# Redoing the beginning of a linear-attention kernel: two images loaded at once, the high half of x taken from x itself, the maximum over partitions on TensorE

## The chip, the cores and the metric

The kernel runs on one core of one Trainium2 chip. The metric is device time in microseconds for one launch, the median of several runs. PE is TensorE, DVE is VectorE, ACT is ScalarE, POOL is GpSimd and SP is SyncE, which here only issues transfers. The trace comes from one profiled execution, and its times count from the first instruction.

## The reference

For 16 images x of 256 channels by 4096 positions, all in float32:

```python
xn = group_norm(x, 32 groups)                      # no affine part
q, k, v = w_qkv @ xn; q = relu(q); k = relu(k)
kv  = k^T @ [v, 1]                                 # a 256 x 257 matrix per image
out = (q @ kv)[:, :-1] / ((q @ kv)[:, -1:] + 1e-5)
y   = batch_norm(w_proj @ out)                     # given mean, variance, gamma, beta
result = x + y
```

## The kernel before

**Tiling.** An image is 8 chunks of 512 positions (NCH = 8), with 256 channels as 2 halves of 128 partitions, so there are 128 chunks. A chunk g has two units, u = 2g and 2g+1, of 256 positions. Every product keeps float32 accuracy by splitting its operands into a high and a low float16 part and adding three matmuls (high by high, high by low, low by high).

**Slots.** All engines run through the same written-out order of slots s = 0, 1, 2, ..., and each slot has two halves, i = 0 and i = 1. In half u = 2s+i PE does these blocks, one after the other: the keys of unit u (lines 663 to 665, 12 matmuls); the sums of unit u-1, keys times transposed x (lines 682 to 684, 12 matmuls); from slot 10 on the queries of unit u-20 (lines 700 to 702, 12 matmuls); from slot 12 on one output block (lines 717 to 719, 6 matmuls of double width); and in slots 10, 18, 26, ... a product (lines 732 to 734). So slots 0 to 9 hold two blocks a half, slots 10 and 11 three, and the others four. An image ends at slots 8, 16, 24, ..., which this document calls boundary slots: there the sums are scaled into `bx` (lines 369 and 375 on ACT, 568 to 580 on DVE), transposed into `by`, and used two slots later.

**What feeds PE.** For chunk g, DVE takes statistics (`channel_stats`, line 488), and after 8 chunks `group_stats` gives mean and deviation (3 stages, one for each half, begun at i = 1 of slot 5 of an image). POOL normalises x into `xn` (line 300), ACT rounds `xn` to the high part (`split_hi`, line 333), and POOL subtracts to get the low part (`split_lo`, line 305). The keys wait for `s_xlo`, and SP's DMA transpose of the chunk (`turn_x`) too. In slot s ACT and POOL prepare chunk s+1.

**The loop between ACT and DVE.** In each half ACT does, in this order: `q_hi` of the last unit (line 358), `k_hi` (line 339), something more, and `q_relu` (line 349). The something more is `split_hi(s+1)` where i = 0, in a boundary slot also `sums_out` and `queries_weights`, and `add_bias(s-2)` where i = 1 (line 343, the constant of the batch norm added to x in place). DVE does `denominators` (lines 544 and 547), `finish` (line 563), `k_lo` (line 539), `q_lo` (line 553), and where i = 1 the statistics of chunk s+10. `q_hi` waits for the reciprocal of `denominators`, which waits for the `q_relu` of the half before; PE's sums of unit u wait for `k_lo(u)`.

**Queues.** SP issues w_qkv and 11 chunks of x first, and then in slot s: a store, `turn_q`, `turn_x(s+1)`, in boundary slots `turn_between`, and the load of chunk s+11. The ring of x has 24 chunks. PE's units of keys and of queries have two PSUM banks each, so each engine may run about one half ahead of the next.

**Once only.** At the start the weights are scaled, transposed and split, the projection product is formed on PE, and small vectors are computed (`vectors`, lines 471 to 482, in slot 0 on DVE). POOL's `partition_all_reduce` (line 291) gives the largest scale over the partitions.

Of the kernel before, what the change touches and what calls it, by code (L numbers as in the profile page):

```python
# [7 lines left out]
ALU = mybir.AluOpType  # L8
# [3 lines left out]
P = 128  # L12
# [4 lines left out]
TINY = 1e-30  # L17


def attention_program(nc, x, w_qkv, w_proj, gamma, beta, bn_mean, bn_var, out):  # L20
# [22 lines left out]
    LOADS = 8  # L43

# [17 lines left out]
    with ctx:  # L62
# [19 lines left out]
        pv = late[:, 12 * C:14 * C].rearrange("p (h c) -> p h c", h=H)  # L82

# [44 lines left out]
        gneg = sb("gneg", [P, 2, H])  # L128
        grstd = sb("grstd", [P, 2, H])
# [21 lines left out]
        s_w3 = sem("s_w3")  # L151
# [4 lines left out]
        s_wmax = sem("s_wmax")  # L156
        s_wabs = sem("s_wabs")
# [50 lines left out]

        block = ctx.enter_context(nc.Block())

        @block.sync
        def _(sp):
# [20 lines left out]
            def turn_x(g):  # L233
                sp.wait_ge(s_xlo, g + 1)
# [28 lines left out]
            sp.dma_start(w3[:, :, :], wqkv_d).then_inc(s_w3, 16)  # L263
            for g in range(LEAD):
# [19 lines left out]
        @block.gpsimd  # L284
        def _(pool):
            nc.gpsimd.memset(ident[:, :], 0.0).then_inc(s_id, 1)
            pool.wait_ge(s_id, 1)
            nc.gpsimd.affine_select(out=ident[:, :], in_=ident[:, :], compare_op=ALU.not_equal, fill=1.0,
                                    base=0, pattern=[[-1, P]], channel_multiplier=1).then_inc(s_id, 1)
            pool.wait_ge(s_rrm, 1)  # L290
            nc.gpsimd.partition_all_reduce(rall[:, :], rrm[:, :], P, bass.bass_isa.ReduceOp.max
                                           ).then_inc(s_rall, 1)

            def normalise(g):
                b = g // NCH
                pool.wait_ge(s_norm, b + 1)
                if g:
                    pool.wait_ge(s_xlo, g)
                for h in range(H):
                    nc.gpsimd.tensor_scalar(xn[:, h, :], xs[:, g % XR, h, :], gneg[:, b % 2, h:h + 1],  # L300
                                            grstd[:, b % 2, h:h + 1], ALU.add, ALU.mult).then_inc(s_xn, 1)

            def split_lo(g):
                pool.wait_ge(s_xhi, g + 1)
                nc.gpsimd.tensor_tensor(xsp[:, g % SR, 1], xn[:, :, :], xsp[:, g % SR, 0], ALU.subtract  # L305
                                        ).then_inc(s_xlo, 1)

            for g in range(NC):
                normalise(g)
                split_lo(g)  # L310

        @block.scalar
        def _(act):
            A = nc.scalar
            act.dma_start(wp[:, :, :], wproj_d).then_inc(s_wp, 16)
# [3 lines left out]
            for n, dst in enumerate((wkh, wpt)):  # L319
                act.wait_ge(s_wt, n + 1)  # L320
                A.copy(dst[:, :, :], ps_two(4 + n)).then_inc(s_wthi, 1)
            act.wait_ge(s_bnv, 1)
            A.activation(bs[:, 1, :], bs[:, 0, :], ACT.Sqrt).then_inc(s_bnsqrt, 1)

# [16 lines left out]
            def add_bias(g):  # L341
                for h in range(H):
                    A.activation(xs[:, g % XR, h, :], xs[:, g % XR, h, :], ACT.Identity,  # L343
                                 bias=obias[:, h:h + 1], scale=1.0).then_inc(s_xb, 1)
# [39 lines left out]
            split_hi(0)  # L384
            for s in range(NC + OLAG):
                for i in range(2):
# [26 lines left out]
        def _(dve):  # L413
# [11 lines left out]
            def weights_scale():  # L425

                def largest():
                    dve.wait_ge(s_w3, 16)
                    for h in range(H):
                        V.tensor_reduce(rmax[:, :, h], w3[:, h, 0:2 * C].rearrange("p (j i) -> p j i", j=2),  # L430
                                        AX, ALU.max, apply_absolute_value=True).then_inc(s_wmax, 1)

                def floored():
                    dve.wait_ge(s_wmax, H)
                    V.tensor_scalar_max(rmax[:, :, :], rmax[:, :, :], TINY).then_inc(s_wmax, 1)

                def inverted():
                    dve.wait_ge(s_wmax, H + 1)
                    V.reciprocal(rinv[:, :, :], rmax[:, :, :]).then_inc(s_wmax, 1)
                    V.tensor_tensor(rr[:, :], rmax[:, 0, :], rmax[:, 1, :], ALU.mult).then_inc(s_wmax, 1)  # L440

                def scaled():
                    dve.wait_ge(s_wmax, H + 3)
                    for j, dst in ((1, wnk), (0, wnq)):
                        for h in range(H):
                            V.tensor_scalar(dst[:, h, :], w3[:, h, j * C:(j + 1) * C], rinv[:, j, h:h + 1],
                                            None, ALU.mult).then_inc(s_wabs, 1)
                    V.tensor_reduce(rrm[:, :], rr[:, :], AX, ALU.max).then_inc(s_rrm, 1)

                return largest, floored, inverted, scaled  # L450
# [18 lines left out]
            def vectors():  # L469
# [7 lines left out]
                step(V.tensor_tensor(oscale[:, :], oscale[:, :], pmax[:, :], ALU.mult))  # L477
                dve.wait_ge(s_rall, 1)
                step(V.tensor_scalar_max(rallc[:, :], rall[:, :], TINY))
# [10 lines left out]
            STAT_STEPS = 17  # L490

            def group_stats(b):
# [101 lines left out]
            between = list(weights_scale())  # L594
            between.pop(0)()
            for g in range(NCH):
                channel_stats(g)
                if between:
                    between.pop(0)()
                if g == NCH // 2:  # L600
                    batch_variance()
                if g == NCH // 2 + 1:
                    keys_weights()
            for stage in group_stats(0):
                stage()
            projection()
            stages = []
            for s in range(HALVES // 2 + 1):
                for i in range(2):
# [11 lines left out]
                    if s == 0 and i == 0:  # L621
                        vectors()
                        channel_stats(NCH)
                        projection_lo()
                    if s == 0 and i == 1:
                        channel_stats(NCH + 1)
# [5 lines left out]
                    if i == 1 and s + LEAD - 1 < NC:  # L632
# [7 lines left out]
        def _(pe):  # L640
# [11 lines left out]
            def keys(u):  # L652
                g, i = divmod(u, 2)
                if i == 0:
                    pe.wait_ge(s_xlo, g + 1)
# [86 lines left out]
            pe.wait_ge(s_wthi, 2)  # L742
            for h in range(H):
# [6 lines left out]
            for s in range(HALVES // 2 + 1):  # L750
                for i in range(2):
# [44 lines left out]
```

## Time and profile before

| | before |
|---|---|
| median of 3 runs | 1424.74 us (1422.83 to 1425.78) |
| the profiled execution | 1423.89 us, of which the span is 1422.1 us |
| mean granted TensorE clock | 0.997 |
| PE, busy share | 97% |
| DVE, ACT, POOL, busy share | 70%, 62%, 33% |
| DMA queue of SP, share of 16 engines | 87.8% |

The span is what the trace covers; 1.8 us of the device time lie around it. The matmuls overlap, so a busy share of 97% counts overlapping pieces once and says that PE seldom stands still.

### The profile page before, as it was taken

How to read it: one execution, taken by the hardware profiler on the slowest of the kernel's cores; microseconds unless marked ns; L12 is line 12 of the kernel's file. 1: busy time of each engine (PE TensorE's matmuls, PEld its weight loads, DVE VectorE, ACT ScalarE, POOL GpSimd, SP SyncE). 2: the span in 40 equal slices, each digit the busy share in tenths (PEclk: the TensorE clock that was granted, in tenths of full speed). 3: DMA queues.
4: the chain of work that ended last, by engine and by line, in shares of the span. 5: the costliest groups of instructions: out<-in, count | busy, mean ns of one | idle time of the engine just before them, and what ended most of it. 6: DMA issues, size and time to landing. Idle time of an engine off the chain costs nothing.

```text
span 1422.1 us, 29272 instructions
## 1 busy us (share of the span) xinstructions
PE 1377.9 (97%) x10964; PEld 1071.7 (75%) x10964; DVE 992.0 (70%) x2242; ACT 885.9 (62%) x2278; POOL 473.3 (33%) x391
## 2 busy tenths in 40 slices
PE   3889999999999999999999999999999999999998
PEld 2778777777777777777777777777777777777764
DVE  5557867677686776867677686776867677675476
ACT  2456666656666666666656666666666656666664
POOL 2553333324333333333324333333333324333100
PEclk9999999999999999999999999999999999999999
DMA  6788998989999898998989888998998989876678
GB/s 207 148 175 182 208 204 198 211 199 204 205 200 214 192 222 194 207 209 195 213 199 212 202 195 213 185 228 195 208 211 193 213 195 218 197 161 146 139 169 202
DMA packets 637181, 279.80 MB, mean 197 GB/s; under 512 B 570992, under 2 KB 571248, under 8 KB 637040
## 3 DMA queue, kind: packets, MB, share of 16 engines
q1 hardware_dynamic: 635680, 277.66, 87.8%
q8 instruction: 87, 1.43, 0.4%
q10 hardware_dynamic: 1360, 0.27, 0.1%
q14 instruction: 54, 0.44, 0.1%
HBM read 68.16 MB, written 67.11 MB: 95 GB/s over the span
## 4 chain that ended last, share of the span: by engine, by line
PE 86%; ACT 1%; DVE 1%; issue 0%; ACTq 0%; DVEq 0%
PE ps L700 7%; PE ps L702 7%; PE ps L701 7%; PE ps L717 7%; PE ps L719 7%; PE ps L718 7%; PE ps L682 7%; PE ps L683 7%; PE ps L684 7%; PE ps L663 7%; PE ps L665 7%; PE ps L664 7%; PE ps L732 0%; PE ps L733 0%; PE ps L734 0%; ACT ps L349 0%
## 5 line engine op out<-in xcount | busy, mean ns | idle before, releaser
L305 POOL TENSOR_TENSOR xsp<-xn,xsp 128x1024 f16<-128x1024 f32 x128 | 272.1, 2126 | 719.2 <-ACT xsp L333 719.2
L358 ACT ACTIVATE late<-ps,rden 128x256 f16<-128x256 f32 x512 | 214.5, 470 | 258.1 <-DVE rden L547 258.1
L539 DVE SCALAR_TENSOR_TENSOR klo<-ps,khi 128x512 f16<-128x512 f32 x256 | 177.0, 691 | 245.7 <-ACT khi L339 245.3
L663 PE MATMUL ps<-wkh,xsp 128*128 128x256 f16 x1024 | 280.5, 274 | 12.1 <-POOL xsp L305 12.1
L682 PE MATMUL ps<-xt,khi 128*128 128x258 f16 x1024 | 280.8, 274 | 8.0 <-DVE klo L539 5.7
L684 PE MATMUL ps<-xt,klo 128*128 128x258 f16 x1024 | 281.8, 275 | 0.0
L700 PE MATMUL ps<-by,xsp 128*128 128x256 f16 x1024 | 278.8, 272 | 2.7 <-DVE late L553 2.7
L664 PE MATMUL ps<-wkl,xsp 128*128 128x256 f16 x1024 | 280.5, 274 | 0.0
L665 PE MATMUL ps<-wkh,xsp 128*128 128x256 f16 x1024 | 280.4, 274 | 0.0
L683 PE MATMUL ps<-xt,khi 128*128 128x256 f16 x1024 | 279.7, 273 | 0.0
L702 PE MATMUL ps<-by,xsp 128*128 128x256 f16 x1024 | 279.1, 273 | 0.0
L701 PE MATMUL ps<-by,xsp 128*128 128x256 f16 x1024 | 279.0, 272 | 0.0
L349 ACT ACTIVATE ps<-ps 128x256 f32<-128x256 f32 x512 | 192.1, 375 | 125.1 <-PE ps L702 125.1
L300 POOL TENSOR_SCALAR xn<-xs,gneg,grstd 128x512 f32<-128x512 f32 x256 | 200.1, 791 | 129.2 <-DVEq L533 109.4
L553 DVE SCALAR_TENSOR_TENSOR late<-ps,rden,late 128x256 f16<-128x256 f32 x512 | 222.0, 475 | 7.0 <-ACT late L358 7.0
L339 ACT ACTIVATE khi<-ps 128x512 f16<-128x512 f32 x256 | 152.8, 597 | 72.3 <-PE ps L665 70.5
L563 DVE SCALAR_TENSOR_TENSOR xs<-ps,oscale,xs 128x512 f32<-128x512 f32 x256 | 191.7, 749 | 3.7 <-PE ps L719 3.7
L544 DVE TENSOR_SCALAR lifted<-den,deps 128x2 f32<-128x2 f32 x256 | 100.4, 392 | 119.0 <-ACT ps L349 116.3
L717 PE MATMUL ps<-late,mt 128*128 128x512 f16 x480 | 181.9, 379 | 0.0
L718 PE MATMUL ps<-late,mt 128*128 128x512 f16 x480 | 181.9, 379 | 0.0
L719 PE MATMUL ps<-late,mt 128*128 128x512 f16 x480 | 181.9, 379 | 0.0
L343 ACT ACTIVATE xs<-xs,obias 128x512 f32<-128x512 f32 x256 | 170.4, 720 | 0.0
(101 smaller groups left out, 1808.9 us busy)
## 6 DMA issues: line engine op xcount, KB each, us to landing
xs<-in_x SPq DMA_DIRECT2D x128, 512.0 KB, 4.5
out<-xs SPq DMA_DIRECT2D x127, 512.0 KB, 3.2
xt<-xsp SPq DMA_TRANSPOSE x128, 4.9
late<-late SPq DMA_TRANSPOSE x120, 4.6
late<-in_L_conv_w_qkv SPq DMA_DIRECT2D x1, 768.0 KB, 5.3
out<-xs SPq DMA_DIRECT2D x2, 256.0 KB, 3.0
late<-in_L_conv_w_proj ACTq DMA_DIRECT2D x1, 256.0 KB, 5.5
by<-bx SPq DMA_TRANSPOSE x16, 4.9
```

What stands on the lines that cost most here:

```text
L663: T.matmul(k_out, x_hi[:, h, at], wkh[:, h, :], start=(h == 0), stop=False)
L664: T.matmul(k_out, x_hi[:, h, at], wkl[:, h, :], start=False, stop=False)
L665: last = T.matmul(k_out, x_lo[:, h, at], wkh[:, h, :], start=False, stop=(h == H - 1))
L682: T.matmul(ps_sum(h), kh, ones, start=(first and n == 0), stop=False)
L683: T.matmul(ps_sum(h)[:, :, 0:P], kh, lo, start=False, stop=False)
L684: last = T.matmul(ps_sum(h), kl, ones, start=False, stop=(final and n == 1))
L700: T.matmul(q_out, x_hi[:, h, at], wq[:, 0, h, :], start=(h == 0), stop=False)
L701: T.matmul(q_out, x_hi[:, h, at], wq[:, 1, h, :], start=False, stop=False)
L702: last = T.matmul(q_out, x_lo[:, h, at], wq[:, 0, h, :], start=False, stop=(h == H - 1))
L717: T.matmul(ps[:, 6 + i, :], mt[:, b % 2, h, 0, at], q_high, start=(h == 0), stop=False)
L718: T.matmul(ps[:, 6 + i, :], mt[:, b % 2, h, 0, at], q_low, start=False, stop=False)
L719: last = T.matmul(ps[:, 6 + i, :], mt[:, b % 2, h, 1, at], q_high, start=False, stop=(h == H - 1))
```

## The change

Five things are edited.

1. **Loads.** w_qkv comes in three parts of 256 KB. SP's order becomes: the part for the keys, the 8 chunks of image 0, w_proj, the parts for v and q, and the 8 chunks of image 1 (EARLY = 16). From slot 5 on, chunk s+11 is loaded as before.
2. **High half from x.** `split_hi` no longer reads `xn`: it is two activations from x, of 128x512 each, with scale `grstd` and bias `gshift` = gneg x grstd, which is one new step of DVE in `group_stats`. ACT so runs beside POOL's `normalise`. In ACT's order `split_hi(s+1)` now stands behind `sums_out` and `queries_weights`.
3. **Chunk 0 in two halves,** so that the keys of unit 0 need only half a chunk.
4. **Bias later and in bunches.** `add_bias` must not change x before both parts are taken from it. It starts in slot 10, at most two chunks a slot, and none in slots 7 and 0 of an image. The list `bias_at` that the code builds: slots 10 to 14 and 17 to 21 two chunks each, slot 22 one; then 25, 26, 33, 34, 41, 42, ... two each and the other allowed slots one; at the end two in slot 129 and one in slot 130.
5. **Setup.** The keys' weights are scaled first (`keys_scale`), the queries' in slot 1 (`queries_scale`). The maximum over partitions is a PE transpose of a broadcast column in slot 2 and a DVE reduction in slot 4 (`attention_scales`). `vectors` moves from slot 0 to slot 3. Statistics of chunks 8 to 10 come before slot 0, those of chunk 11+s in slots 0 to 4.

```diff
+            sp.dma_start(w3[:, :, part(1)], wqkv_d[:, :, part(1)]).then_inc(s_wk, 16)
+            for g in range(NCH):
+                load(g)
+            sp.dma_start(wp[:, :, :], wproj_d).then_inc(s_wp, 16)
+            sp.dma_start(w3[:, :, part(2)], wqkv_d[:, :, part(2)]).then_inc(s_wv, 16)
+            sp.dma_start(w3[:, :, part(0)], wqkv_d[:, :, part(0)]).then_inc(s_wq, 16)
+            for g in range(NCH, EARLY):
                 load(g)
...
-                if i == 0 and s + LEAD < NC:
+                if i == 0 and EARLY <= s + LEAD < NC:
                     load(s + LEAD)
...
-            pool.wait_ge(s_rrm, 1)
-            nc.gpsimd.partition_all_reduce(rall[:, :], rrm[:, :], P, bass.bass_isa.ReduceOp.max
-                                           ).then_inc(s_rall, 1)
...
-            def split_hi(g):
-                act.wait_ge(s_xn, H * (g + 1))
+            def split_hi(g, i=1, at=slice(0, CH)):
+                b = g // NCH
+                act.wait_ge(s_norm, b + 1)
                 if g >= SR:
                     act.wait_ge(s_q, 2 * (g - SR + 1))
-                A.copy(xsp[:, g % SR, 0], xn[:, :, :]).then_inc(s_xhi, 1)
+                for h in range(H):
+                    last = A.activation(xsp[:, g % SR, 0, h, at], xs[:, g % XR, h, at], ACT.Identity,
+                                        bias=gshift[:, b % 2, h:h + 1], scale=grstd[:, b % 2, h:h + 1])
+                last.then_inc(s_xhi, 1)
...
                     if u < 2 * NC:
                         k_hi(u)
-                    if i == 0 and s + 1 < NC:
-                        split_hi(s + 1)
                     if s and s % NCH == 0 and s <= NC and i == 0:
                         sums_out(s // NCH - 1)
                         queries_weights(s // NCH - 1)
+                    if i == 0 and s + 1 < NC:
+                        split_hi(s + 1)
...
-                    if i == 1 and 0 <= s - 2 < NC:
-                        if s == 2:
+                    if i == 1:
+                        if s == BIASES:
                             act.wait_ge(s_consts, 1)
-                        add_bias(s - 2)
+                        for g in bias_at.get(s, ()):
+                            add_bias(g)
...
+                    step(V.tensor_tensor(gshift[:, b % 2, :], gneg[:, b % 2, :], grstd[:, b % 2, :], ALU.mult))
...
                     if s == 0 and i == 0:
-                        vectors()
-                        channel_stats(NCH)
                         projection_lo()
-                    if s == 0 and i == 1:
-                        channel_stats(NCH + 1)
+                    if s == 1 and i == 0:
+                        queries_scale()
+                    if s == 3 and i == 0:
+                        vectors()
+                    if s == 4 and i == 0:
+                        attention_scales()
+                    if s < 5 and i == 1:
+                        channel_stats(NCH + 3 + s)
...
+                    if s == 2 and i == 0:
+                        pe.wait_ge(s_rrm, 1)
+                        T.transpose(ps[:, 6, 0:P], wide[:, :], ident[:, :]).then_inc(s_rall, 1)
```

## Rows read from the trace of the kernel before

**Rows 1.** Waits of PE, 0 to 160 us: total us, times, longest.

```profile
PE ps L663 <- POOL xsp L305: 12.1, 2, 9.9
PE ps L682 <- DVE klo L539: 5.7, 2, 3.6
```

**Rows 2.** Stretches: length, busy per engine, clock, DMA share, GB/s.

```profile
4.00:20.00 16.00, 5.71 (x16) 4.10 (x16) 12.37 (x28) 3.94 (x5) 0.38 (x1) 1.00 1.02 359
24.00:26.00 2.00, 0.00 (x0) 0.00 (x0) 1.65 (x7) 0.00 (x0) 1.05 (x2) 1.00 0.00 0
240.00:320.00 80.00, 80.00 (x645) 62.50 (x644) 57.45 (x131) 51.99 (x134) 25.89 (x21) 1.00 0.91 208
```

**Rows 3.** Timeline, 18 to 28 us: start, duration, engine, line, operation.

```profile
18.20 2.47 DVE L488 BATCH_NORM_STATS2 bst<-xs 128x6 f32<-128x512 f32 x4
...
24.95 1.53 POOL L300 TENSOR_SCALAR xn<-xs,gneg,grstd 128x512 f32<-128x512 f32 x2 [10.37 <-DVEq L533]
...
26.51 1.04 ACT L333 CAST xsp<-xn 128x1024 f16<-128x1024 f32 x1 [2.72 <-POOL xn L300]
...
27.64 2.12 POOL L305 TENSOR_TENSOR xsp<-xn,xsp 128x1024 f16<-128x1024 f32 x1 [1.16 <-ACT xsp L333]
```

**Rows 4.** PE's timeline, slot 10: keys 20, sums 19 begin.

```profile
98.12 0.28 PE L663 MATMUL ps<-wkh,xsp 128*128 128x256 f16 x1
...
99.44 0.27 PE L682 MATMUL ps<-xt,khi 128*128 128x258 f16 x1
```

**Rows 5.** Timeline at 34 us, POOL and DVE together.

```profile
34.27 2.13 POOL L305 TENSOR_TENSOR xsp<-xn,xsp 128x1024 f16<-128x1024 f32 x1 [2.81 <-ACT xsp L333]
34.27 2.13 DVE L773 TENSOR_TENSOR bs<-bs 128x2 f32<-128x2 f32 x1
```

**Rows 6.** DMA issues of the page: count, median us to landing.

```profile
xt<-xsp SPq DMA_TRANSPOSE x128, 4.9
```

**Rows 7.** ACT's timeline, slots 10 and 11.

```profile
106.06 0.59 ACT L339 ACTIVATE khi<-ps 128x512 f16<-128x512 f32 x1
106.54 1.34 ACT L343 ACTIVATE xs<-xs,obias 128x512 f32<-128x512 f32 x2
107.77 0.38 ACT L349 ACTIVATE ps<-ps 128x256 f32<-128x256 f32 x1
...
110.45 0.60 ACT L339 ACTIVATE khi<-ps 128x512 f16<-128x512 f32 x1
110.93 1.05 ACT L333 CAST xsp<-xn 128x1024 f16<-128x1024 f32 x1
111.86 0.39 ACT L349 ACTIVATE ps<-ps 128x256 f32<-128x256 f32 x1
...
115.18 0.60 ACT L339 ACTIVATE khi<-ps 128x512 f16<-128x512 f32 x1
```

**Rows 8.** ACT's timeline, slot 69 (i = 1) to boundary slot 72.

```profile
729.85 0.60 ACT L339 ACTIVATE khi<-ps 128x512 f16<-128x512 f32 x1 [0.41 <-PE ps L665]
...
735.69 0.60 ACT L339 ACTIVATE khi<-ps 128x512 f16<-128x512 f32 x1
...
741.91 0.60 ACT L339 ACTIVATE khi<-ps 128x512 f16<-128x512 f32 x1
...
747.40 0.60 ACT L339 ACTIVATE khi<-ps 128x512 f16<-128x512 f32 x1
...
756.50 0.60 ACT L339 ACTIVATE khi<-ps 128x512 f16<-128x512 f32 x1
...
758.96 0.84 ACT L369 ACTIVATE bx<-ps,rks 128x256 f16<-128x256 f32 x2 [0.92 <-issue]
...
763.32 0.60 ACT L339 ACTIVATE khi<-ps 128x512 f16<-128x512 f32 x1
```

**Rows 9.** DVE's timeline in the same boundary slot.

```profile
758.79 1.46 DVE L571 TENSOR_TENSOR ksr<-ksum,rho 128x2 f32<-128x2 f32 x1
```

**Rows 10.** PE's timeline there: the sums of the boundary slot's second unit begin.

```profile
766.35 0.27 PE L682 MATMUL ps<-xt,khi 128*128 128x258 f16 x1
```

More of the change, by code:

```diff
@@ L43, in attention_program @@
     LOADS = 8
+    EARLY = 2 * NCH
+    BIASES = NCH + 2
+    bias_at = {}
+    for slot in range(BIASES, NC + 4):
+        due = sum(len(chunks) for chunks in bias_at.values())
+        if slot % NCH not in (0, NCH - 1):
+            bias_at[slot] = range(due, min(due + 2, slot - 1, NC))
+    assert sum(len(chunks) for chunks in bias_at.values()) == NC
     LAST_SUMS = 2 * (NC + QLAG - NCH)
@@ L82, in attention_program @@
         pv = late[:, 12 * C:14 * C].rearrange("p (h c) -> p h c", h=H)
+        wide = late[:, 14 * C:14 * C + P]
         den = sb("den", [P, 2, 2])
@@ L128, in attention_program @@
         gneg = sb("gneg", [P, 2, H])
+        gshift = sb("gshift", [P, 2, H])
         grstd = sb("grstd", [P, 2, H])
@@ L149, in ps_two @@
             return ps[:, bank, :].rearrange("p (g c) -> p g c", g=H)
-        s_w3 = sem("s_w3")
+        s_wk = sem("s_wk")
+        s_wv = sem("s_wv")
+        s_wq = sem("s_wq")
         s_wp = sem("s_wp")
@@ L156, in attention_program @@
         s_wmax = sem("s_wmax")
+        s_qmax = sem("s_qmax")
         s_wabs = sem("s_wabs")
@@ L207, in attention_program, with split_count @@
         SMALL_LOADS = 4
+        def split_count(g, i=1):
+            return 1 + i if g == 0 else g + 2
         block = ctx.enter_context(nc.Block())
@@ L233, in turn_x @@
             def turn_x(g):
-                sp.wait_ge(s_xlo, g + 1)
+                sp.wait_ge(s_xlo, split_count(g))
                 if g >= 2:
@@ L261, in turn_between, with part @@
                                        ).then_inc(s_by, 16)
-            sp.dma_start(w3[:, :, :], wqkv_d).then_inc(s_w3, 16)
-            for g in range(LEAD):
+            def part(j):
+                return slice(j * C, (j + 1) * C)
+            sp.dma_start(w3[:, :, part(1)], wqkv_d[:, :, part(1)]).then_inc(s_wk, 16)
[5 more added lines that the diff above has]
+            for g in range(NCH, EARLY):
                 load(g)
@@ L289, in _, with normalise @@
                                     base=0, pattern=[[-1, P]], channel_multiplier=1).then_inc(s_id, 1)
-            pool.wait_ge(s_rrm, 1)
-            nc.gpsimd.partition_all_reduce(rall[:, :], rrm[:, :], P, bass.bass_isa.ReduceOp.max
-                                           ).then_inc(s_rall, 1)
-            def normalise(g):
+            def normalise(g, at=slice(0, CH)):
                 b = g // NCH
@@ L297, in normalise, with split_lo @@
                 if g:
-                    pool.wait_ge(s_xlo, g)
+                    pool.wait_ge(s_xlo, split_count(g - 1))
                 for h in range(H):
-                    nc.gpsimd.tensor_scalar(xn[:, h, :], xs[:, g % XR, h, :], gneg[:, b % 2, h:h + 1],
+                    nc.gpsimd.tensor_scalar(xn[:, h, at], xs[:, g % XR, h, at], gneg[:, b % 2, h:h + 1],
                                             grstd[:, b % 2, h:h + 1], ALU.add, ALU.mult).then_inc(s_xn, 1)
[L303 to L308, printed above, removed]
+            def split_lo(g, i=1, at=slice(0, CH)):
+                pool.wait_ge(s_xn, H * split_count(g, i))
+                pool.wait_ge(s_xhi, split_count(g, i))
+                nc.gpsimd.tensor_tensor(xsp[:, g % SR, 1, :, at], xn[:, :, at], xsp[:, g % SR, 0, :, at],
+                                        ALU.subtract).then_inc(s_xlo, 1)
+            for i in range(2):
+                half = slice(i * CH // 2, (i + 1) * CH // 2)
+                normalise(0, half)
+                split_lo(0, i, half)
+            for g in range(1, NC):
                 normalise(g)
@@ L314, in _ @@
             A = nc.scalar
-            act.dma_start(wp[:, :, :], wproj_d).then_inc(s_wp, 16)
             for n, v in enumerate((gamma, beta, bn_mean, bn_var)):
@@ L318, in _ @@
                               allow_slow_non_contiguous=True).then_inc(s_w, 16)
-            for n, dst in enumerate((wkh, wpt)):
-                act.wait_ge(s_wt, n + 1)
-                A.copy(dst[:, :, :], ps_two(4 + n)).then_inc(s_wthi, 1)
+            act.wait_ge(s_wt, 1)
+            A.copy(wkh[:, :, :], ps_two(4)).then_inc(s_wthi, 1)
             act.wait_ge(s_bnv, 1)
             A.activation(bs[:, 1, :], bs[:, 0, :], ACT.Sqrt).then_inc(s_bnsqrt, 1)
+            act.wait_ge(s_wt, 2)
+            A.copy(wpt[:, :, :], ps_two(5)).then_inc(s_wthi, 1)
             def group_std(b):
@@ L341, in add_bias @@
             def add_bias(g):
+                act.wait_ge(s_xlo, split_count(g))
+                act.wait_ge(s_xhi, split_count(g))
                 for h in range(H):
@@ L383, in _ @@
             group_std(0)
-            split_hi(0)
+            for i in range(2):
+                split_hi(0, i, slice(i * CH // 2, (i + 1) * CH // 2))
             for s in range(NC + OLAG):
@@ L423, in _ @@
                 V.memset(xt[:, n].rearrange("p l h n c -> p (l h n) c")[:, :, P:P1], 1.0).then_inc(s_ones, 1)
[L425 to L450, printed above, removed]
@@ new lines, in keys_scale @@
+            def keys_scale():
+                dve.wait_ge(s_wk, 16)
+                V.tensor_reduce(rmax[:, 1, :], w3[:, :, C:2 * C], AX, ALU.max, apply_absolute_value=True
+                                ).then_inc(s_wmax, 1)
+                dve.wait_ge(s_wmax, 1)
+                V.tensor_scalar_max(rmax[:, 1, :], rmax[:, 1, :], TINY).then_inc(s_wmax, 1)
+                dve.wait_ge(s_wmax, 2)
+                V.reciprocal(rinv[:, 1, :], rmax[:, 1, :]).then_inc(s_wmax, 1)
+                dve.wait_ge(s_wmax, 3)
+                for h in range(H):
+                    V.tensor_scalar(wnk[:, h, :], w3[:, h, C:2 * C], rinv[:, 1, h:h + 1], None, ALU.mult
+                                    ).then_inc(s_wabs, 1)
@@ new lines, in queries_scale @@
+            def queries_scale():
+                dve.wait_ge(s_wq, 16)
+                V.tensor_reduce(rmax[:, 0, :], w3[:, :, 0:C], AX, ALU.max, apply_absolute_value=True
+                                ).then_inc(s_qmax, 1)
+                dve.wait_ge(s_qmax, 1)
+                V.tensor_scalar_max(rmax[:, 0, :], rmax[:, 0, :], TINY).then_inc(s_qmax, 1)
+                dve.wait_ge(s_qmax, 2)
+                V.reciprocal(rinv[:, 0, :], rmax[:, 0, :]).then_inc(s_qmax, 1)
+                V.tensor_tensor(rr[:, :], rmax[:, 0, :], rmax[:, 1, :], ALU.mult).then_inc(s_qmax, 1)
+                dve.wait_ge(s_qmax, 4)
+                V.tensor_reduce(rrm[:, :], rr[:, :], AX, ALU.max).then_inc(s_qmax, 1)
+                dve.wait_ge(s_qmax, 5)
+                V.tensor_copy(wide[:, :], rrm[:, 0:1].to_broadcast([P, P])).then_inc(s_rrm, 1)
+                for h in range(H):
+                    V.tensor_scalar(wnq[:, h, :], w3[:, h, 0:C], rinv[:, 0, h:h + 1], None, ALU.mult
+                                    ).then_inc(s_wabs, 1)
@@ L477, in vectors, with attention_scales @@
                 step(V.tensor_tensor(oscale[:, :], oscale[:, :], pmax[:, :], ALU.mult))
+            def attention_scales():
                 dve.wait_ge(s_rall, 1)
+                step(V.tensor_reduce(rall[:, :], ps[:, 6, 0:P], AX, ALU.max))
                 step(V.tensor_scalar_max(rallc[:, :], rall[:, :], TINY))
@@ L488, in channel_stats @@
                     V.bn_stats(bst[:, h, g % NCH, :], xs[:, g % XR, h, :]).then_inc(s_bst, 1)
-            STAT_STEPS = 17
+            STAT_STEPS = 18
             def group_stats(b):
@@ L592, in projection_lo @@
                                        ).then_inc(s_pvlo, 1)
-            between = list(weights_scale())
-            between.pop(0)()
+            keys_scale()
             for g in range(NCH):
                 channel_stats(g)
-                if between:
-                    between.pop(0)()
-                if g == NCH // 2:
+                if g == 1:
+                    keys_weights()
+                if g == 3:
                     batch_variance()
-                if g == NCH // 2 + 1:
-                    keys_weights()
             for stage in group_stats(0):
@@ L606, in _ @@
             projection()
+            for g in range(NCH, NCH + 3):
+                channel_stats(g)
             stages = []
@@ L621, in _ @@
                     if s == 0 and i == 0:
+                        projection_lo()
+                    if s == 1 and i == 0:
+                        queries_scale()
+                    if s == 3 and i == 0:
                         vectors()
-                        channel_stats(NCH)
-                        projection_lo()
-                    if s == 0 and i == 1:
-                        channel_stats(NCH + 1)
+                    if s == 4 and i == 0:
+                        attention_scales()
+                    if s < 5 and i == 1:
+                        channel_stats(NCH + 3 + s)
                     if s and s % NCH == 0 and s <= NC and i == 0:
@@ L631, in _ @@
                         product_lo(s // NCH - 1)
-                    if i == 1 and s + LEAD - 1 < NC:
+                    if i == 1 and EARLY <= s + LEAD - 1 < NC:
                         channel_stats(s + LEAD - 1)
@@ L653, in keys @@
                 g, i = divmod(u, 2)
-                if i == 0:
-                    pe.wait_ge(s_xlo, g + 1)
+                if i == 0 or g == 0:
+                    pe.wait_ge(s_xlo, split_count(g, i))
                 if u >= 2:
@@ L742, in _ @@
             pe.wait_ge(s_wthi, 2)
+            pe.wait_ge(s_wv, 16)
             for h in range(H):
```

## The prediction

> **What bounds the kernel now.** I read the stretches first: between 240 and 320 us PE is busy 80.00 of 80 us at full clock [rows 2], so from there to the end time passes only as PE works. In slot 10 a block of PE takes 99.44 - 98.12 = 1.31 us [rows 4], a full half 4 x 1.31 = 5.24 us. Then I read PE's waits: all its large ones lie in the first 90 us, 9.9 of 12.1 us before the first keys, the rest of them at chunk 8, and 5.7 us for `klo` [rows 1]. From the first keys (27.64 + 2.12, about 29.9 us [rows 3]) to slot 10 (98.12) PE has 20 key blocks, 19 of sums and one transpose, 52 us at full clock, in 68 us: 16 us are lost there. So before slot 10 some 46 us aren't PE's work for the units, and any gain must come from these.
>
> The third reading is the one I rest the sign on: how far is ACT behind PE? In the steady part PE never waits, but ACT does not always wait for PE either. Six halves before a boundary `k_hi` has just waited for PE (the first row of [rows 8]); after that its starts are 5.84, 6.22, 5.49, then 9.10 for two halves, and 6.82 us apart [rows 8], 33.47 us, while PE's pace is 6 x 5.24 = 31.44. ACT falls behind, and PE doesn't stop because it needs `k_hi` of a unit only when its sums begin: `k_hi` at 763.32, its sums at 766.35 [rows 8, 10]. `k_hi` and `k_lo` take 1.37 us to there, so 766.35 - 1.37 - 763.32 = 1.66 us are left at the tightest point of each image. The change spends time exactly there.
>
> **The beginning.** (a) 512 KB of weights no longer lie ahead of x, and DVE no longer has the queries' weights between its statistics. The DMA moves 359 GB/s here [rows 2]; the keys' part and image 0 are 4.46 MB, of which some 0.5 are moved by 4 us, so the last lands near 15 to 16 us and its statistics end at 17.3 instead of 20.67 [rows 3]. With 0.2 for `gshift`, the norm is ready at 21.7 instead of 24.9. (b) From there to the first keys were 4.95 us: 1.53 normalise, 1.04 cast, 2.12 subtraction and hand-overs [rows 3]. Half a chunk with ACT beside POOL is 0.85 + 1.06 + 0.2 = 2.1. First keys near 23.9 instead of 29.9, 6.0 earlier. (c) The 16 loads and the weights, 9.4 MB, last until about 29 us at that rate, where the DMA used to stand idle [rows 2]. The transpose of chunk 0, ready at 26, comes behind them: its sums start near 32, not 29.7. (d) The wait for `klo` in slots 0 and 1 (part of the 5.7 us [rows 1]) goes with `vectors`. From 32.0 the first sums take 1.9 (an estimate: PE has just stood still and starts slower), then four blocks of 1.31 follow, so the keys of slot 2 begin at 39.2. The POOL reduction over partitions that goes was hidden: POOL sat idle 10.37 us before its first normalise [rows 3].
>
> (e) From there on a slot is at least 5.25 us (4 blocks). `split_hi` is now 2 x 0.615 = 1.23 us instead of 0.93 (ACT's starts 106.54 to 107.77 and 110.93 to 111.86 [rows 7]; the bias activation has the same shape and also a per-partition operand). After `k_hi` the subtraction ends 0.3 later, and the transpose of 4.9 us [rows 6] hangs on it: 5.5 us a slot, 8 slots to slot 10, 44.0. The loads that leave slots 0 to 4 only make room in SP's queue. (f) The moved DVE work: `queries_scale` about 2.3 us (9 instructions), `vectors` 2.1 (10 steps of 0.2), `attention_scales` 1.1. Behind i = 0 `k_lo` there is 3.2 us of cover, but a small DVE operation that starts beside POOL's subtraction lasts until this ends: 2.13 and 2.13 us from 34.27 [rows 5]. That leaves 1.2, 1.0 and 0.3 us uncovered, 0.3 for the transpose on PE, 0.5 for the group stage of slot 6: 3.3. Without such a meeting it is 0.3, with two meetings each 7. (g) Chunk 8 waits for the second norm, 1.8 us (before 2.2 of the 12.1 [rows 1]); `k_hi` of slot 7's second unit is queued behind this split, but its sums come later still. (h) Boundary slot 8: `split_hi(9)` now waits for PE's sums, 1.31, the scaling, 0.7, `sums_out` and `queries_weights`, 1.6, before its own 1.23 and POOL's 2.12: PE's next key block starts 7.15 us behind the last instead of 4: +3.0. Slot 10 begins at 39.2 + 44.0 + 3.3 + 1.8 + 3.0 = 91.3 instead of 98.1: **gain 6.8 us** (3 to 10).
>
> **Slots 10 to 16, where the ACT-DVE loop is the longer one.** `k_hi` to `k_hi` was 4.39 (i = 1) and 4.73 us (i = 0) [rows 7], against 3.93 of PE in slots 10 and 11. In i = 0 it is 0.48 + cast + POOL's 2.12, behind which `denominators` queue as in [rows 5], + 1.0 for reciprocal and `q_hi`; with the longer split 5.03. In i = 1 a second bias pair adds 1.23, of which 0.6 lies beside DVE's statistics: 5.04 (up to 5.6). Chained on from 106.06 + 0.3 [rows 7], `k_hi` of unit 23 comes at 116.4 and its sums at 117.8 instead of 116.55: 1.25 us of stall. With the group stages in slots 13 and 14 (their halves 5.84, 6.52, 5.69) the next comes to 2.7 in all, and boundary slot 16, treated as below, to **4.1** (0 to 6).
>
> **Each later boundary (slots 24 to 112, 12 of them; at 120 DVE has no statistics left, at 128 no split).** I chain the new halves from 729.85 [rows 8]: 5.84 as before; 6.22 + 0.3 (split); 5.49 + 0.2 (`gshift`); 9.10 + 0.3 for both halves of slot 71 (the bias that is missing there frees nothing, DVE's statistics are as late). `k_hi` at 757.30, 0.8 later than before. Then the boundary half. Before, the cast was done while ACT waited for `rks` (0.92 us idle even so, [rows 8]), and POOL subtracted beside `ksr`, which took 1.46 for that [rows 9]. Now: `rks` at +2.46, `sums_out` and `queries_weights` 1.6 without a hole (`ksr` is free of POOL: that is a gain of 0.5), split 1.23, at 5.29 `q_relu`, POOL's subtraction from 5.49 to 7.61 with `denominators` behind it, 1.0 for reciprocal and `q_hi`: 8.6 us instead of 6.82. `k_hi` at 765.90, sums at 767.27, against 766.35 [rows 10]: **0.92 us each, 11.0 together**. The next chunk's low part, ready at 757.30 + 7.61 = 764.9, meets its key block at 766.35 - 1.31 = 765.0, just in time. On SP `turn_x` is issued 3 us later for it, and `turn_between` and the load behind it: the transpose lands near 773 and is used from slot 74's product on, 5 us later, so I cost that at nothing (without the cover up to 1 us). Behind it ACT has no bias in that slot and two in the next, and by slot 3 of the image it waits for PE again, so nothing carries over and nothing is regained. Bounds: 0 each if `denominators` don't meet the subtraction (the half is then 7.0); 1.6 each if the holes stay.
>
> By the Trainium skill, page SBUF — State Buffer, section "SBUF: two separate sides", VectorE and GpSimd share an exclusive port pair: who starts first keeps it for the whole instruction and the other is blocked. By that rule the reciprocal's input waits for the whole subtraction, and the sum stays as it is; without it the boundary would cost nothing. The trace agrees: 2.13 and 2.13 us.
>
> **The end.** One more pair of bias activations now stands in slot 130, where each half waits on ACT: +0.6 (0 to 1.2).
>
> **Sum.** -6.8 + 4.1 + 11.0 + 0.6 = +8.9 us. The profiled execution took 1423.9, so 1432.8; the median stands 0.8 above it, so 1433.6; I say 1433.5.
>
> **Rivals.** *No recurring stall.* If the boundary half grows by less than 0.9 us, the 1.66 us hold at all 12 boundaries. That is the case if the subtraction and `denominators` pass each other. Against it speak [rows 5, 9]; for it that four small terms must add up. Then 1424 - 6.8 + 2.7 = 1420, down to 1416 if slots 10 to 16 cost less: faster. *Half a stall,* 0.2 to 0.4 a boundary: 1423 to 1427, no difference. *The loop too long everywhere:* 5.03 against 5.24 leaves 0.2 us a half. If the two activations cost 0.6 more than the cast instead of 0.3, ACT never catches up, and each of 14 images loses 1 to 2 us more: 1445. *The beginning gains nothing,* because the transposes queue behind 16 loads (the DMA share is already full at 1.02 [rows 2]) and PE idles: 1439.
>
> The Trainium skill's DMA: Bandwidth & Descriptors, "Queues, rings and completion order", says that each engine takes a ring's descriptors in order. By that the first transpose waits for the loads, as in (c); a transpose that passes them would save 2 us. No row before shows it.
>
> **How the numbers follow.** A launch varies by some 3 us, so 0.2% is what can be told from nothing. Recurring stall of 0.5 us or more with the gain of the beginning: 0.50 (1427 to 1440 its own range); the loop too long: 0.06; no gain at the beginning: 0.06; half a stall 0.12; no stall 0.26. Most of the first three lie above 1427.6: slower 0.60, same 0.14, faster 0.26. The range 1418 to 1441 leaves out about a tenth on either side.
>
> **What would show it.** First keys at 23 to 25 us; slot 10 at 90 to 93; `queries_scale` or `vectors` with one operation of 2 us. In a boundary slot a `lifted` operation of about 1.4 us and `k_hi` 8.6 us after the one before; a wait of PE (L682 before, for `klo`) of about 0.9 us, 12 times. If PE's list of waits has nothing there, the prediction is wrong by 11 us, and the kernel is faster.

## The result

The changed kernel takes 1460.21 us (median of 4 runs, 1459.52 to 1463.64) against 1423.9 us for the kernel before: ratio 1.0258, 95% interval 1.0238 to 1.0279. It is slower by 36 us. The forecast had the sign, one of the three waits that recur, and only a quarter of the size: +9.

The profiled execution has a span of 1458.8 us, 36.7 more than before. First the waits of PE over the whole span (what waited, for whom, total us, times, longest); [rows 1] has those of the kernel before up to 160 us:

```profile
PE ps L778 <- DVE xs L606: 20.6, 14, 2.8
PE ps L728 <- DVE klo L582: 13.8, 18, 1.1
...
PE ps L709 <- POOL xsp L329: 6.3, 6, 2.4
...
PE ps L728 <- DVE bx L617: 4.7, 14, 1.4
PE ps L728 <- DMA xt<-xsp: 3.9, 4, 1.7
```

L778 is the product, L728 the sums, L709 the keys. Of the 9.9 us ahead of the first keys 1.9 are left, and two waits have come that count 14 and 18 times. The product's wait isn't wholly new: over its whole span the kernel before has it once, in slot 130, where it is 2.82 us long now:

```profile
PE ps L732 <- DVE xs L563: 1.6, 1, 1.6
```

In the steady part alone, 175 to 1345 us, the kernel before has no wait at all, and the changed one has these:

```profile
PE ps L778 <- DVE xs L606: 17.8, 13, 1.4
PE ps L728 <- DVE klo L582: 9.8, 12, 0.8
PE ps L728 <- DVE bx L617: 2.7, 12, 0.5
```

A stretch of the steady part (length, busy time of each engine, clock, DMA share, GB/s) says the same: against [rows 2], PE lacks 2.4 us in 80, at the same clock.

```profile
240.00:320.00 80.00, 77.61 (x620) 60.00 (x618) 57.09 (x124) 53.23 (x136) 25.84 (x22) 1.00 0.90 200
```

The beginning in PE's timeline: the first keys, and the keys that open slot 10.

```profile
25.05 0.37 PE L709 MATMUL ps<-wkh,xsp 128*128 128x256 f16 x1 [1.89 <-POOL xsp L329]
...
91.38 0.27 PE L709 MATMUL ps<-wkh,xsp 128*128 128x256 f16 x1
```

Slot 10 begins at 91.38 instead of 98.12 us [rows 4]: the beginning gains 6.7 us. `vectors`, now in slot 3, meets POOL's subtraction as expected; this is its sixth step on DVE, beside 0.16 for its like:

```profile
48.91 2.07 DVE L512 TENSOR_TENSOR bs<-bs,bn 128x2 f32<-128x2 f32 x1
```

Now one image of the steady part on ACT, from slot 69 (i = 1) to the product of slot 74, which answers to [rows 8] (`khi` is line 371, the split line 363):

```profile
746.47 0.60 ACT L371 ACTIVATE khi<-ps 128x512 f16<-128x512 f32 x1
...
752.31 0.60 ACT L371 ACTIVATE khi<-ps 128x512 f16<-128x512 f32 x1
...
758.84 0.60 ACT L371 ACTIVATE khi<-ps 128x512 f16<-128x512 f32 x1
...
774.16 0.60 ACT L371 ACTIVATE khi<-ps 128x512 f16<-128x512 f32 x1
...
776.61 0.84 ACT L403 ACTIVATE bx<-ps,rks 128x256 f16<-128x256 f32 x2 [1.85 <-issue]
...
778.14 1.51 ACT L363 ACTIVATE xsp<-xs,gshift,grstd 128x512 f16<-128x512 f32 x2
...
782.91 0.60 ACT L371 ACTIVATE khi<-ps 128x512 f16<-128x512 f32 x1
...
787.77 1.52 ACT L363 ACTIVATE xsp<-xs,gshift,grstd 128x512 f16<-128x512 f32 x2
789.18 0.39 ACT L383 ACTIVATE ps<-ps 128x256 f32<-128x256 f32 x1
...
793.02 2.56 ACT L377 ACTIVATE xs<-xs,obias 128x512 f32<-128x512 f32 x4
795.48 0.39 ACT L383 ACTIVATE ps<-ps 128x256 f32<-128x256 f32 x1
```

The boundary half is 782.91 - 774.16 = 8.75 us long, where it was 6.82. On DVE and POOL the same half shows why:

```profile
776.45 0.14 DVE L614 TENSOR_TENSOR ksr<-ksum,rho 128x2 f32<-128x2 f32 x1
...
780.46 1.49 DVE L587 TENSOR_SCALAR lifted<-den,deps 128x2 f32<-128x2 f32 x1 [1.68 <-ACT ps L383]
```

```profile
779.80 2.12 POOL L329 TENSOR_TENSOR xsp<-xn,xsp 128x1024 f16<-128x1024 f32 x1 [9.32 <-ACT xsp L363]
```

`ksr` is short now (1.46 before [rows 9]). `lifted`, 128x2 numbers, ends at 781.95, when POOL ends at 781.92. What PE makes of it:

```profile
784.29 0.28 PE L728 MATMUL ps<-xt,khi 128*128 128x258 f16 x1 [0.82 <-DVE klo L582]
```

```profile
796.39 0.23 DVE L587 TENSOR_SCALAR lifted<-den,deps 128x2 f32<-128x2 f32 x1 [0.55 <-ACT ps L383]
...
796.74 0.75 DVE L606 SCALAR_TENSOR_TENSOR xs<-ps,oscale,xs 128x512 f32<-128x512 f32 x1
```

```profile
797.63 0.27 PE L778 MATMUL ps<-pvt,by 128*128 128x256 f16 x1 [1.36 <-DVE xs L606]
```

The wait in the last line is the one that the prediction doesn't have. The product writes PSUM bank 7, into which the last output block ahead of it wrote, so it waits for `finish` of that block (line 606), and `finish` is queued on DVE behind `denominators` (`lifted`, line 587), which wait for `q_relu` (line 383), which in slot 1 of an image stands behind four bias activations (line 377).

**The sum by the trace,** taken where PE's blocks begin, the changed kernel against the one before. Slot 10 begins 6.7 us early, slot 18's product only 0.6 (181.15, before 181.73): 6.2 are lost between. From there to slot 114's product, which comes 34.1 us late (1238.24, before 1204.19), 12 images lose 2.9 each: 0.34 at the wait for `bx`, 0.98 at that for `klo`, 1.53 at the product. Each is the wait of the list (0.2, 0.82, 1.37) and 0.16 more: the list counts from the end of the matmul before, which lasts 0.27 us, and in an unbroken row one begins every 0.11. The next image loses 0.2, and the end, from slot 122's product on, 2.5. So -6.7 + 6.2 + 34.6 + 0.2 + 2.5 = 36.7, with rounding.

The end has two parts. In slot 130 the product waits 2.82 us where it waited 1.64, and then PE's clock falls:

```profile
1400.45 0.27 PE L778 MATMUL ps<-pvt,by 128*128 128x256 f16 x1 [2.82 <-DVE xs L606]
...
1401.24 0.42 PE L779 MATMUL ps<-pvt,by 128*128 128x256 f16 x1
```

```profile
1401.16:1404.57 3.41, 3.41 (x18) 2.44 (x17) 0.95 (x2) 0.60 (x1) 0.00 (x0) 0.50 1.08 197
```

For 3.41 us the granted clock is 0.50, which is 1.2 GHz, and slot 130's output block begins another 1.66 us later against before, where the clock stays at 1.00 there. Ahead of both 0.7 is gained, where the queries of slot 129 wait less.

### The profile page after: what moved, and what is told of

Its sections match the earlier page's. It is cut to its first block and busy times, and to the rows that moved or that the text cites. A ratio compares the mean times of both kernels' runs of the same rounds, so it can differ in the third digit from the quotient of the medians.

```text
span 1458.8 us, 29682 instructions
## 1 busy us (share of the span) xinstructions
PE 1384.3 (95%) x10965; PEld 1066.8 (73%) x10965; DVE 1025.1 (70%) x2262; ACT 933.5 (64%) x2408; POOL 467.8 (32%) x393
## 3 DMA queue, kind: packets, MB, share of 16 engines
q8 instruction: 87, 1.43, 0.4%
## 5 line engine op out<-in xcount | busy, mean ns | idle before, releaser
L329 POOL TENSOR_TENSOR xsp<-xn,xsp 128x1024 f16<-128x1024 f32 (+1 forms) x129 | 272.2, 2110 | 763.4 <-ACT xsp L363 763.2
L728 PE MATMUL ps<-xt,khi 128*128 128x258 f16 x1024 | 279.9, 273 | 22.6 <-DVE klo L582 13.8
L709 PE MATMUL ps<-wkh,xsp 128*128 128x256 f16 x1024 | 279.9, 273 | 6.3 <-POOL xsp L329 6.3
L587 DVE TENSOR_SCALAR lifted<-den,deps 128x2 f32<-128x2 f32 x256 | 142.4, 556 | 161.6 <-ACT ps L383 159.0
L323 POOL TENSOR_SCALAR xn<-xs,gneg,grstd 128x512 f32<-128x512 f32 (+1 forms) x258 | 194.9, 765 | 138.0 <-DVEq L576 117.9
L363 ACT ACTIVATE xsp<-xs,gshift,grstd 128x512 f16<-128x512 f32 (+1 forms) x258 | 194.3, 807 | 2.3 <-DVEq L576 2.3
```

The lines of the kernel that those rows point to most:

```text
L329: nc.gpsimd.tensor_tensor(xsp[:, g % SR, 1, :, at], xn[:, :, at], xsp[:, g % SR, 0, :, at], ALU.subtract).then_inc(s_xlo, 1)
L709: T.matmul(k_out, x_hi[:, h, at], wkh[:, h, :], start=(h == 0), stop=False)
L728: T.matmul(ps_sum(h), kh, ones, start=(first and n == 0), stop=False)
```

## The experiments

Each time is set against the kernel before, run beside it on the same chip (1423.6 to 1424.2 us).

**The order alone.**

```diff
-                    if s and s % NCH == 0 and s <= NC and i == 0:
-                        sums_out(s // NCH - 1)
-                        queries_weights(s // NCH - 1)
                     if i == 0 and s + 1 < NC:
                         split_hi(s + 1)
+                    if s and s % NCH == 0 and s <= NC and i == 0:
+                        sums_out(s // NCH - 1)
+                        queries_weights(s // NCH - 1)
```

> The changed kernel with one thing undone: in ACT's order the split of chunk s+1 stands ahead of sums_out and queries_weights again. Theory A (the recurring loss comes from the length of the boundary half, 8.75 us from k_hi to k_hi, on both of PE's waits): the half falls to about 7.3, the 0.8 us waits for klo and the 1.4 us waits of the product for finish go to nearly 0; the wait for bx grows from 0.2 to about 1.2 us an image, because POOL's subtraction again lies beside ksr. About 1441 us. Theory B (the bunched bias is the cause of the product's wait): only the klo waits go, about 1449 us.

1443.09 us, ratio 1.0133 (1.0117 to 1.0148): 17 us back. The boundary half of slot 72 is 7.35 us. In the steady part the waits for `klo` and those of the product are gone; the first line is what is left there, the second is slot 130's wait, from the list over the whole span.

```profile
PE ps L728 <- DVE bx L617: 17.6, 12, 1.7
PE ps L778 <- DVE xs L606: 2.8, 1, 2.8
```

So the length of the boundary half carried the product's wait too, although that comes four halves later (theory A). In its place `bx` is late by 1.5 us a boundary (1.2 expected), because the subtraction lies beside `ksr` again: `sums_out` is short of time in either order.

**The bias alone.**

```diff
-        if slot % NCH not in (0, NCH - 1):
-            bias_at[slot] = range(due, min(due + 2, slot - 1, NC))
+        bias_at[slot] = range(due, min(due + 2, slot - 1, NC))
```

> The changed kernel with the bias of one chunk in every slot, also in slots 7 and 0 of an image, once it has caught up (two a slot from slot 10 to 17). Theory A (length of the boundary half): the half stays 8.75 and the klo waits stay 0.8; without the second pair in slot 1 the product's wait falls by 0.65 to about 0.7 us an image: about 1451 us. Theory B (the bunches are the cause of the product's wait): that wait goes altogether, about 1441 us.

1453.53 us, ratio 1.0207 (1.0192 to 1.0222). Between 175 and 1345 us the wait for `klo` stays at 9.8 us, that of the product falls from 17.8 to 10.0: 1.33 in slot 18, before which the bias still comes two chunks a slot, and 0.73 in each later image. The bunches are half of the product's wait and no more.

**The cast alone.**

```diff
+                if g > 0:
+                    act.wait_ge(s_xn, H * split_count(g))
+                    A.copy(xsp[:, g % SR, 0], xn[:, :, :]).then_inc(s_xhi, 1)
+                    return
                 for h in range(H):
```

> The changed kernel with the high half cast from xn again for all chunks but 0; the late place in ACT's order and the bunched bias stay. Theory A: the split costs 0.93 instead of 1.41 us, the boundary half about 8.3, the klo waits go to 0 to 0.2, the product's wait stays near 1 us: about 1437 us. Rival C (the extra 0.5 us of ACT in every slot is the whole loss, wherever the split stands): about 1424 us, no waits left.

1439.49 us, ratio 1.0111 (1.0094 to 1.0128), 21 us back. The wait for `klo` is 0.3 in all in the steady part, that of the product 11.8, 0.91 an image. The longer split matters, but it isn't the whole (rival C falls).

**POOL's subtraction in two instructions.**

```diff
-                nc.gpsimd.tensor_tensor(xsp[:, g % SR, 1, :, at], xn[:, :, at], xsp[:, g % SR, 0, :, at],
-                                        ALU.subtract).then_inc(s_xlo, 1)
+                for h in range(H):
+                    last = nc.gpsimd.tensor_tensor(xsp[:, g % SR, 1, h, at], xn[:, h, at],
+                                                   xsp[:, g % SR, 0, h, at], ALU.subtract)
+                last.then_inc(s_xlo, 1)
```

> The changed kernel with POOL's subtraction issued as two instructions of 128x512 instead of one of 128x1024, the same work. Theory A with the blocked denominators: if DVE gets in between the two, the 128x2 operation (lifted) waits 1.1 us less, i = 0 halves and the boundary half get up to 1.0 us shorter, the klo waits go and the product's wait falls below 0.5: about 1430 us. If POOL's second instruction comes first again, nothing changes: 1460 us. If denominators were not held by the subtraction at all, nothing changes either and lifted keeps its length.

1420.53 us, ratio 0.9976 (0.9966 to 0.9985): 40 us back, faster than the kernel before, and 9 more than I expected. The order, the longer split and the bunches are all still there. In a boundary slot of this kernel `lifted` ends 1.1 us before the pair of subtractions does, where it ended with the single one:

```profile
756.38 2.27 POOL L330 TENSOR_TENSOR xsp<-xn,xsp 128x512 f16<-128x512 f32 x2 [8.20 <-ACT xsp L365]
```

```profile
757.05 0.51 DVE L589 TENSOR_SCALAR lifted<-den,deps 128x2 f32<-128x2 f32 x1 [1.68 <-ACT ps L385]
```

```profile
750.74 0.60 ACT L373 ACTIVATE khi<-ps 128x512 f16<-128x512 f32 x1
...
758.52 0.60 ACT L373 ACTIVATE khi<-ps 128x512 f16<-128x512 f32 x1
```

The half is 7.78 us instead of 8.75, although POOL's work grew from 2.12 to 2.27. Of the three waits 0.3 us of the product's is left in the steady part, in slot 18, and behind it slot 130's 2.82 as it was.

**The product behind the queries.**

```diff
-                    if s > 2 and s % NCH == 2 and s <= NC + 2 and i == 0:
-                        product(s // NCH - 1)
                     if 0 <= s - QLAG < NC:
                         queries(2 * (s - QLAG) + i)
+                    if s > 2 and s % NCH == 2 and s <= NC + 2 and i == 0:
+                        product(s // NCH - 1)
```

> The changed kernel with PE's product of slots 10, 18, ... placed behind the queries of the same half instead of ahead of them. The step that the prediction lacked was that the product waits for finish of the last output block (they share a PSUM bank). Theory A: the 1.4 us wait lies behind 1.31 us of queries, falls to about 0.1 us an image, and 14 images save about 18 us: 1442 us. Rival: the wait is only passed on, because ACT's cast of the product then comes 1.3 us later and q_relu behind it: 1455 to 1460 us.

1444.29 us, ratio 1.0139 (1.0122 to 1.0156): 16 us back. The product's wait is left only in slot 130 (1.5 us), `klo` stays at 9.8. An image now loses 1.56 us and not 2.9: of the product's 1.53 some 0.2 is left, in a gap too short for the list, and the rest isn't passed on. This is the missing term, measured by itself; the clock, which doesn't fall in slot 130 here, is part of the 16 us, and against it this execution begins slot 10 2.4 us later than the changed kernel's did (see below).

**The bunches in the kernel before.**

```diff
+        if slot < NCH + 2 or slot % NCH not in (0, NCH - 1):
+            bias_at[slot] = range(due, min(due + 2, slot - 1, NC))
...
-                        add_bias(s - 2)
+                        for g in bias_at.get(s, ()):
+                            add_bias(g)
```

> The kernel before with one thing of the change: the bias in bunches, none in slots 7 and 0 of an image and two chunks in slots 1 and 2. Theory A: ACT has the slack, finish of slot 1 ends about 0.6 us before the product needs it, no wait of PE: 1424 to 1426 us (one pair more at the end). Theory B (the bunches alone make the product wait): 14 waits of over 1 us, about 1440 us.

1425.51 us, ratio 1.0014 (1.0004 to 1.0023). In the steady part the bunches alone cost nothing; there they cost only on top of a long boundary half. At the end they cost by themselves: slot 130's wait is 2.83 us, the clock falls to 0.50 for 3.41 us, and from slot 122 on this kernel loses 2.4 us against before, nearly the 2.5 of the changed one. (Slot 10 begins 1.3 us earlier in this execution, so the whole looks cheaper.)

**Cast and order together.** Both edits of above in the changed kernel.

> The changed kernel with the cast from xn (all chunks but 0) and the split ahead of sums_out again; the beginning's loads, the moved setup and the bunched bias stay. Theory A: the recurring loss is gone but for about 0.2 us an image for bx, the gain of the beginning stays: 1419 to 1422 us. If the beginning had given nothing it would be 1427 or more.

1426.09 us, ratio 1.0015 (1.0006 to 1.0024), a miss by 4 to 7 us. Slots 10 to 17 eat more of the gain than I had allowed: slot 10 begins at 89.7, 8.5 us early, slot 18's product at 175.85, 5.9 early. `bx` still has 12 waits, 3.4 us by the list and 5.1 where the blocks begin, and the end with its bunches loses 2.4 again.

**A better version, first try.** Cast for chunks above 10, order and bias as in the kernel before, the bias begun in slot 5 (`BIASES = 5`).

> A version meant to beat both: the changed beginning, high half from x for chunks 0 to 10 and cast from xn behind them, split ahead of sums_out, one bias a slot, begun in slot 5 where ACT still has time. Theory A: slot 10 begins 8 to 9 us earlier than before, no recurring waits: 1414 to 1417 us.

1421.38 us, ratio 0.9982 (0.9972 to 0.9991), a miss by 4 to 7 us again. Slot 10 begins 8.5 us early as expected and slot 18's product 7.9 (173.85), but against before 12 waits for `bx` (3.4 us) are new. `ksr`, held by the subtraction for 1.53 us, is late there. It was held for 1.46 before without a wait of PE; that `gshift` makes ACT the little later that it takes is likely and was not tried.

**With the subtraction in two instructions.** Three kernels in one comparison: that version; the kernel before with nothing else; and that version with the high half from x for every chunk.

> The changed beginning with the usual order (split ahead of sums_out), one bias a slot from slot 5 on, the high half from x for chunks 0 to 10 and cast from xn behind them, and POOL's subtraction as two instructions of 128x512. Theory A: the gain of the beginning (slot 18's product about 8 us earlier) is kept, and the 0.3 us an image that PE still waited for bx goes, because ksr is held by half a subtraction only: 1416 to 1418 us. Rival: what is left is other work, and it stays at 1421.

> The kernel before with POOL's subtraction as two instructions and nothing else. Theory A (shorter holding of the port matters only where ACT's lateness exceeds the slack of 1.7 us): no change in the steady part, 0 to 2 us less in slots 5 to 16: 1422 to 1424 us. Rival D (two instructions are better in themselves, whatever the slack): the same 40 us as in the changed kernel would be a sign of that, so well below 1415.

> As the version with the changed beginning and two subtractions, but with the high half from x for every chunk, as in the change. Theory A: with the shorter holding ACT has slack for the 0.5 us more of each slot, so the same time within 1 us, 1416 to 1419 us. Rival C (the longer split is a cost of its own): 0.2 us or more for each boundary and group stage, 1420 or more.

1414.88 us, ratio 0.9937 (0.9925 to 0.995); 1422.73 us, ratio 0.9993 (0.9984 to 1.0002); 1414.88 us, ratio 0.9938 (0.9924 to 0.9951). In the kernel before, with slack, two instructions change nothing that can be told (rival D falls). In the other two the steady part has no wait of PE, `ksr` lasts 0.56 and 1.03 us, and the beginning's gain arrives whole: slot 18's product is 7.1 and 8.7 us early, slot 130's 7.5 and 9.1. Both are 1 us better than the least that I expected. With the slack restored the longer split costs nothing (rival C falls again). Both beat both kernels: 9 us below before, 45 below the change.

## Why the prediction was wrong, point by point

- **What bounds the kernel: right for the steady part, incomplete.** It is PE's, and the slack is what ACT's lateness leaves. Every experiment that shortened the boundary half gave time back. But not all of PE's large waits lie in the first 90 us, as the prediction says: its [rows 1] end at 160 us, and slot 130's 1.6 us are outside them.
- **The beginning: right in the sum,** slot 10 at 91.38 for 91.3, and partly by luck. The first keys came at 25.05, not 23.9: the statistics ended at 18.1 instead of 17.3, and half a chunk on POOL took 1.09 + 1.15 us, not 0.85 + 1.06. The transpose of chunk 0 made up for it. It was issued at 27.24, not 26, but used 4.65 us later and not 6, so the first sums began at 31.89 for 32 and the keys of slot 2 at 39.1 for 39.2. As 4.65 us is what any transpose takes here (median 4.6 to landing), this doesn't show that it stood behind the loads, as (c) has it. `vectors` met the subtraction once, as said (2.07 us). The luck is the clock: the kernels of "The bias alone" and "The product behind the queries" have the same code up to slot 10 and begin it at 93.36 and 93.74. In both the granted clock is 0.50 for 3.41 us, from 86.6 and from 87.1; in the profiled execution of the changed kernel it is 1.00 there, and in that of the kernel before it is 0.50 from 86.3. The prediction has no such term; the gain is 4.4 to 6.7 us.
- **The loop in slots 10 to 16: right within a half us.** The sums of unit 33 begin at 167.80 instead of 169.91, so 6.7 - 2.1 = 4.6 us are lost to there, 4.1 foretold. Of the 4.6, 0.7 is slot 16's wait for `bx`, 1.43 us instead of 0.76, which the sum doesn't have.
- **The boundary half: right.** 8.75 us for 8.6, and the sums behind it 0.98 us later for 0.92 (a wait of 0.82), 12 times, by the mechanism named. The trace agrees with the rule of the Trainium skill, SBUF — State Buffer, "SBUF: two separate sides", that whoever starts first has the shared ports for the whole instruction: `lifted` ends with the subtraction, and splitting that one instruction moves 40 us.
- **"Behind it ACT has no bias in that slot and two in the next, and by slot 3 of the image it waits for PE again, so nothing carries over": this step failed.** I chained `k_hi` against the sums only. ACT does wait for PE again from the second half of slot 2 on, as said, but until then it is late: `k_hi` of slot 73's second unit comes 0.86 us before it would hold up its sums, 3.04 before the change, so ACT is 2.2 us later against PE. And at slot 2 the product needs something else, the eviction of the last output block, whose bank it takes. The wait stands in `product` in the code (line 727 before); in the trace of before it had cover everywhere but in slot 130. It costs 1.37 us by the list and 1.53 by the blocks, in slot 18 and in each of 12 later images, and 1.2 more in slot 130, 21 us together by the blocks, where the prediction has nothing.
- **Split, mis-sized:** 2 x 0.615 us was taken from the bias activation; it is 789.18 - 787.77 = 1.41 us for the pair, 0.48 more than the cast and not 0.3. That makes an i = 0 half 5.26 us (787.29 to 792.55), as long as PE's, so a late ACT catches up only in the other halves. The rival "the loop too long everywhere" begins at 0.6 more; it didn't come, as ACT has caught up by slot 3 of every image.
- **Left out of the sum:** the wait of the sums for `bx`, 0.34 us at each boundary by the blocks. I had found the next chunk's low part "just in time" for its key block and not looked at what the sums need.
- **The end: mis-sized,** +2.5 for +0.6 (0 to 1.2). The cause is more bias activations there, as foretold, and the bunches in the kernel before show 2.4 by themselves. But what counts is the second pair in slot 129, ahead of slot 130's product: it makes the product's wait 1.2 longer, and the clock that falls with it costs 1.66, and neither was in the term.
- **The rivals.** "No recurring stall" would have needed the subtraction and `denominators` to pass each other, which is what the split subtraction brings about, and 1420 was foretold for it, 1420.5 measured. That is luck in part: slot 18's product is 5.5 us early there, where the sum has 4.1, and the end takes 2.4, where it has nothing.

## What to carry to other kernels

When an engine may run late within a slack, list every consumer that waits for it or for what is queued behind it, the waits that cost nothing now as well: the code has them all, while the trace of before had this one in a single place out of fifteen, at its very end. A stretch of lateness costs at each of them until it is worked off. And where two engines block each other for the length of an instruction, the length of that one instruction is a latency of everything small behind it. Here cutting it in two gave 40 us, reordering the work 17.

## What the runs showed of the hardware that I had not expected

- Two activations of 128x512 from SBUF to float16 with a per-partition scale and bias take 1.41 us a pair, where the same with float32 output and a constant scale takes 1.23 (106.54 to 107.77 [rows 7]). Which of the two differences makes it was not tried.
- DVE gets in between two POOL instructions that follow each other without a wait: `lifted` lasts 0.51 us instead of 1.49, for 0.15 us more of POOL.
- A pause of PE can cost more than its length. In slot 130 six of the kernels here wait 2.8 us (the changed one, those of the order, the cast, both together, the two subtractions, and the bunches in the kernel before). In all six the granted clock is 0.50 for 3.4 us from there, and the output block comes 1.5 to 1.7 us later than by the wait alone. In the seven that wait 1.5 or 1.6 us there it stays at 1.00. In slots 0 to 10 it falls in some executions and not in others of the same code.
